# Splitting the second layer's weights and activations into fp16 pairs under power-of-two scales instead of four-byte pairs

**Trace summary.** The page is one execution under the profiler, slowest core; times in us unless marked ns, Lnnn a source line. Parts: engine busy times, 40 slices in busy tenths (PEclk is TensorE's granted clock), DMA queues, the critical chain, the costliest instruction groups (busy, mean ns, idle before and its releaser), DMA issues.

```text
span 2612.0 us, 45334 instructions
## 1 busy us (share of the span) xinstructions
PE 2586.0 (99%) x14594; PEld 2089.3 (80%) x14594; DVE 2176.3 (83%) x6161; ACT 980.6 (38%) x1946; POOL 12.8 (0%) x20
## 2 busy tenths in 40 slices
PE   7999999999999999999999999999999999999998
PEld 5888888888888888888888888888888888888886
DVE  8888888888888888888888888888888888888886
ACT  5333333333333333333333333333333333333333
POOL 1000000000000000000000000000000000000000
PEclk8999999999999999999999999999999999999999
DMA  4111111111111111111111111111111111111110
GB/s 155 43 50 44 46 42 47 47 46 42 47 47 46 42 45 49 46 42 46 48 46 42 45 49 46 42 45 50 46 42 44 50 46 42 43 51 46 42 50 17
DMA packets 58318, 124.72 MB, mean 48 GB/s; under 512 B 6384, under 2 KB 22784, under 8 KB 58304
## 3 DMA queue, kind: packets, MB, share of 16 engines
q1 hardware_dynamic: 58048, 123.76, 14.3%
q0 software_dynamic: 256, 0.79, 0.1%
HBM read 90.97 MB, written 33.55 MB: 48 GB/s over the span
## 4 chain that ended last, share of the span: by engine, by line
PE 98%; DVE 1%; DMA 0%; issue 0%; ACT 0%; SPq 0%; DVEq 0%
PE h_ps L305 14%; PE h_ps L306 14%; PE h_ps L311 14%; PE y_ps L305 9%; PE y_ps L311 9%; PE y_ps L306 9%; PE l_ps L305 5%; PE l_ps L306 5%; PE l_ps L311 5%; PE gz_ps L320 2%; PE gz_ps L327 2%; PE gz_ps L321 2%; PE adj_ps L343 1%; PE l_ps L375 1%; PE gx_ps L320 1%; PE l_ps L372 1%
## 5 line engine op out<-in xcount | busy, mean ns | idle before, releaser
L305 PE MATMUL h_ps<-w_hi,gxT_hi 128*128 128x512 f32 x1024 | 417.9, 408 | 0.7 <-DVE w_lo L860 0.7
L305 PE MATMUL y_ps<-w_hi,gzT_hi 128*128 128x512 f32 x1024 | 415.5, 406 | 0.1
L306 PE MATMUL h_ps<-w_lo,gxT_hi 128*128 128x512 f32 x1024 | 406.5, 397 | 0.0
L306 PE MATMUL y_ps<-w_lo,gzT_hi 128*128 128x512 f32 x1024 | 406.0, 396 | 0.0
L797 DVE SCALAR_TENSOR_TENSOR h<-h_ps,dn,b_all 128x512 f32<-128x512 f32 x256 | 192.2, 751 | 158.2 <-PE h_ps L311 151.3
L311 PE MATMUL y_ps<-w_hi,gzT_lo 128*128 128x512 f32 x1024 | 291.9, 407 | 0.0
L311 PE MATMUL h_ps<-w_hi,gxT_lo 128*128 128x512 f32 x1024 | 281.8, 397 | 0.0
L509 ACT ACTIVATE gzT_hi<-gz_ps 128x512 fp32r<-128x512 f32 x256 | 153.2, 599 | 289.2 <-PE gz_ps L327 280.0
L484 ACT ACTIVATE h<-h 128x512 f32<-128x512 f32 x128 | 80.9, 632 | 442.9 <-DVE h L797 442.9
L305 PEld LDWEIGHTS h_ps<-w_hi,gxT_hi 128*128 128x128 f32 x1024 | 193.5, 189 | 54.5 <-issue 1.1
L311 PEld LDWEIGHTS h_ps<-w_hi,gxT_lo 128*128 128x128 f32 x1024 | 193.4, 189 | 47.4
(11 more groups left out here) (107 smaller groups left out, 4974.0 us busy)
## 6 DMA issues: line engine op xcount, KB each, us to landing
x_in<-in_x_pair SPq DMA_DIRECT2D x128, 512.0 KB, 3.6
out<-y_out SPq DMA_DIRECT2D x128, 256.0 KB, 2.0
adj_in<-in_adj_pair SPq DMA_DIRECT2D x128, 128.0 KB, 2.1
stage_a<-in_W0T SPq DMA_DIRECT2D x4, 512.0 KB, 6.6
stage_b<-in_W1T SPq DMA_DIRECT2D x4, 512.0 KB, 9.7
stage_a<-in_W2T SPq DMA_DIRECT2D x4, 512.0 KB, 7.6
b_all<-in_b POOLq DMA_DIRECT2D x1, 512.0 KB, 6.7
b_all<-in_b POOLq DMA_DIRECT2D x1, 256.0 KB, 7.2
```

The source lines that it names most:

```text
L305: nc.tensor.matmul(ps[:, :], hi[:, k * P:(k + 1) * P], w_hi[k], start=(first and k == 0), stop=False)
L306: nc.tensor.matmul(ps[:, :], hi[:, k * P:(k + 1) * P], w_lo[k], start=False, stop=False)
```

**Starting point.**

| | before |
|---|---|
| time, median of 3 executions | 2613.64 us (2613.07 to 2613.9) |
| span of the profiled execution | 2612.0 us |
| TensorE matmuls | 14594, mean granted clock 0.996 |
| busy share of TensorE, VectorE, ScalarE | 99%, 83%, 38% |
| `h_ps<-w_hi,gxT_hi`, `h_ps<-w_lo,gxT_hi`, `h_ps<-w_hi,gxT_lo` | 1024 matmuls of 512 columns each |
| `y_ps<-w_hi,gzT_hi`, `y_ps<-w_lo,gzT_hi`, `y_ps<-w_hi,gzT_lo` | 1024 matmuls of 512 columns each |
| weight load of 128x128, four-byte / fp16 | mean 189 / 99 ns |

**Computes.**

```python
# layer 0
agg = einsum('bij,bjf->bif', adj, x) / maximum(deg, EPS)
x = layernorm(x + relu(einsum('bnf,of->bno', concatenate([x, agg], 2), W)))
# layer 1: hypergraph_conv(x, adj, W, b) = D^-1 H B^-1 H^T (x @ W.T) + b,  G = H B^-1 H^T
h = relu(hypergraph_conv(x, adj, W1, b1))
h = layer_norm(h, gamma, beta)
y = hypergraph_conv(h, adj, W2, b2) + x
out = layernorm(x + y)
```

**Patch.** The split parts of W1, W2, `gxT` and `gzT` become fp16. The activations' parts are scaled by 8 (from their sum that carries 256 x 256) as they leave PSUM. The weights' parts are scaled by a power of two found on the chip: VectorE takes the maximum of the absolute values over the staged weights (for W2 times gamma), TensorE spreads it to all partitions by a product of ones with a diagonal, and VectorE cuts it to its exponent and inverts it. The inverse scales go into the node scale, which becomes two numbers. The splitting of W1 and W2 waits for these scales, so its place in the orders of ScalarE and VectorE moves.

```diff
-        w1_hi = sb("w1_hi", [P, KD, DH], F32R)
+        w1_hi = sb("w1_hi", [P, KD, DH], F16)
-        gxT_hi = sb("gxT_hi", [P, D], F32R)
+        gxT_hi = sb("gxT_hi", [P, D], F16)
...
+            def spread_max(n):
+                pe.wait_ge(diag_done, n + 1)
...
+                nc.tensor.matmul(gz_ps[n][:, 0:P], ones[:, :], max_diag[:, n, :], start=True, stop=True).then_inc(
+                    spread_done, 1)
...
             make_G(0)
             transpose_adj(0)
             layer0(0)
+            spread_max(0)
             make_G(1)
             aggregate_x1(0, 0)
             transpose_adj(1)
             layer1_w1(0)
+            spread_max(1)
...
-                nc.scalar.activation(gxT_hi[:, :], gx_ps[:, :], ACT.Identity).then_inc(gxT_hi_done, 1)
+                nc.scalar.activation(gxT_hi[:, :], gx_ps[:, :], ACT.Identity, scale=AGG_SCALE / PART_SCALE ** 2).then_inc(
+                    gxT_hi_done, 1)
...
-                nc.vector.tensor_tensor(gxT_lo[:, :], gx_ps[:, :], gxT_hi[:, :].bitcast(F32),
-                                        ALU.subtract).then_inc(gxT_lo_done, 1)
+                nc.vector.scalar_tensor_tensor(out=gxT_lo[:, :], in0=gx_ps[:, :], scalar=AGG_SCALE / PART_SCALE ** 2,
+                                               in1=gxT_hi[:, :], op0=ALU.mult, op1=ALU.subtract).then_inc(
+                    gxT_lo_done, 1)
...
+            def weight_scale(n):
+                dve.wait_ge(spread_done, n + 1)
+                nc.vector.reduce_max(top[:, n:n + 1], gz_ps[n][:, 0:P], axis=AX_X).then_inc(top_found, 1)
...
+                nc.vector.tensor_scalar(top_floor[:, n:n + 1].bitcast(I32), top[:, n:n + 1].bitcast(I32), 0x7F800000,
+                                        None, ALU.bitwise_and).then_inc(top_floored, 1)
...
+                nc.vector.reciprocal(top_inv[:, n:n + 1], top_floor[:, n:n + 1]).then_inc(top_inverted, 1)
+                nc.vector.tensor_scalar_mul(unscale[:, n:n + 1], top_floor[:, n:n + 1],
+                                            1.0 / (WEIGHT_TOP * AGG_SCALE)).then_inc(unscaled, 1)
...
+                nc.vector.tensor_scalar_mul(w_scale[:, n:n + 1], top_inv[:, n:n + 1], WEIGHT_TOP).then_inc(w_scaled, 1)
+            def w1_top():
+                for j in range(PIECES):
+                    dve.wait_ge(w1_loaded[j], 16)
+                nc.vector.reduce_max(col_max[:, 0:1], stage_b[:, :, :].rearrange("p k n -> p (k n)"), axis=AX_X,
+                                     apply_absolute_value=True).then_inc(col_top_done, 1)
+            def w2_top():
+                for j in range(PIECES):
+                    dve.wait_ge(w2_loaded[j], 16)
+                nc.vector.reduce_max(col_max[:, 2:2 + KH], stage_a[:, :, :], axis=AX_X,
+                                     apply_absolute_value=True).then_inc(col_max_done, 1)
...
             xw_low(0)
-            weights_low(W1_AT, W1_AT + 1)
+            w1_top()
+            spread_top(0)
             residual0(0, 0)
             stats0(0)
             degrees(0)
             dve.wait_ge(st0_done, 1)
             aggregate0()
-            weights_low(W1_AT + 1, W1_AT + 2)
+            weight_scale(0)
             normalise_x1(0, 0)
-            weights_low(W1_AT + 2, W1_AT + 3)
             x1_low(0, 0)
-            node_scale(0, 0)
             node_bias_scale(0, 0)
             copy_G(1, 1)
-            weights_low(W1_AT + 3, W2_AT)
+            weights_low(W1_AT, W2_AT)
             gxT_low(0)
             xT_low(1, 1)
             adjT_low(1)
+            w2_top()
+            spread_top(1)
+            weight_scale(1)
+            w2_columns()
+            node_scale(0, 0)
             weights_low(W2_AT, W2_AT + KH // 2)
```

More of the change, by code:

```diff
@@ L36 @@
 F16 = mybir.dt.float16
+I32 = mybir.dt.int32
 AX_X = mybir.AxisListType.X
@@ L42 @@
 TINY = 1.1754944e-38
+WEIGHT_TOP = 256.0
+AGG_SCALE = 8.0
+MAX_FLOOR = 2.0 ** -100
 def later(g, n):
@@ L81, in two_layer_graph_kernel @@
         w0_lo = sb("w0_lo", [P, K0, D], F32R)
-        w1_hi = sb("w1_hi", [P, KD, DH], F32R)
-        w1_lo = sb("w1_lo", [P, KD, DH], F32R)
-        w2_hi = sb("w2_hi", [P, KH, D], F32R)
-        w2_lo = sb("w2_lo", [P, KH, D], F32R)
+        w1_hi = sb("w1_hi", [P, KD, DH], F16)
+        w1_lo = sb("w1_lo", [P, KD, DH], F16)
+        w2_hi = sb("w2_hi", [P, KH, D], F16)
+        w2_lo = sb("w2_lo", [P, KH, D], F16)
+        col_max = sb("col_max", [P, 2 + KH])
+        gamma_abs = sb("gamma_abs", [P, KH])
+        max_diag = sb("max_diag", [P, 2, P])
+        top = sb("top", [P, 2])
+        top_floor = sb("top_floor", [P, 2])
+        top_inv = sb("top_inv", [P, 2])
+        w_scale = sb("w_scale", [P, 2])
+        w2_scale = sb("w2_scale", [P, KH])
+        unscale = sb("unscale", [P, 2])
         stage_a = sb("stage_a", [P, K0, D])
@@ L112, in two_layer_graph_kernel @@
         dcol = sb("dcol", [P, 3])
-        dn = sb("dn", [P, 2, 2])
+        dn = sb("dn", [P, 2, 3])
         xT_hi = sb("xT_hi", [P, D], F32R)
@@ L121, in two_layer_graph_kernel @@
         x1_lo = sb("x1_lo", [P, D], F16)
-        gxT_hi = sb("gxT_hi", [P, D], F32R)
-        gxT_lo = sb("gxT_lo", [P, D], F32R)
+        gxT_hi = sb("gxT_hi", [P, D], F16)
+        gxT_lo = sb("gxT_lo", [P, D], F16)
         h = sb("h", [P, DH])
@@ L127, in two_layer_graph_kernel @@
         z_lo = sb("z_lo", [P, DH], F16)
-        gzT_hi = sb("gzT_hi", [P, DH], F32R)
-        gzT_lo = sb("gzT_lo", [P, DH], F32R)
+        gzT_hi = sb("gzT_hi", [P, DH], F16)
+        gzT_lo = sb("gzT_lo", [P, DH], F16)
         bias_y = sb("bias_y", [P, D])
@@ L164, in two_layer_graph_kernel @@
         w_hi_done, w_lo_done = sem("w_hi_done"), sem("w_lo_done")
+        col_max_done, gamma_abs_done, gamma_max_done, col_top_done, diag_done, spread_done = (
+            sem("col_max_done"), sem("gamma_abs_done"), sem("gamma_max_done"), sem("col_top_done"),
+            sem("diag_done"), sem("spread_done"))
+        top_found, top_guarded, top_floored, top_inverted, w_scaled, w2_scaled, unscaled = (
+            sem("top_found"), sem("top_guarded"), sem("top_floored"), sem("top_inverted"),
+            sem("w_scaled"), sem("w2_scaled"), sem("unscaled"))
         v_multiplied, v_added = sem("v_multiplied"), sem("v_added")
@@ L208, in two_layer_graph_kernel @@
             ks = slice(j * KD // PIECES, (j + 1) * KD // PIECES)
-            parts.append((stage_b[:, ks, :], w1_hi[:, ks, :], w1_lo[:, ks, :], None, w1_loaded[j]))
+            parts.append((stage_b[:, ks, :], w1_hi[:, ks, :], w1_lo[:, ks, :], w_scale[:, 0:1], w1_loaded[j]))
         for k in range(KH):
-            parts.append((stage_a[:, k, :], w2_hi[:, k, :], w2_lo[:, k, :], k, w2_loaded[k * PIECES // KH]))
+            parts.append((stage_a[:, k, :], w2_hi[:, k, :], w2_lo[:, k, :], w2_scale[:, k:k + 1],
+                          w2_loaded[k * PIECES // KH]))
         v_terms = stage_b[:, :, :].rearrange("p k (h n) -> p (k h) n", n=D)
@@ L410, in aggregate_z @@
                         pe.wait_ge(gzT_lo_done[n], g)
+                    else:
+                        pe.wait_ge(top_found, n + 1)
                     cols = slice(n * BANK, (n + 1) * BANK)
@@ L415, in aggregate_z @@
                     lo_by_G(gz_ps[n], z_lo[:, cols], p).then_inc(gz_ready[n], 1)
+            def spread_max(n):
+                pe.wait_ge(diag_done, n + 1)
+                if n == 0:
+                    pe.wait_ge(G_lo_done, 1)
+                    pe.wait_ge(dsum_done, 1)
+                nc.tensor.matmul(gz_ps[n][:, 0:P], ones[:, :], max_diag[:, n, :], start=True, stop=True).then_inc(
+                    spread_done, 1)
             def spread_v():
@@ L508, in gzT_high @@
                     c = slice(n * BANK, (n + 1) * BANK)
-                    nc.scalar.activation(gzT_hi[:, c], gz_ps[n][:, :], ACT.Identity).then_inc(gzT_hi_done[n], 1)
+                    nc.scalar.activation(gzT_hi[:, c], gz_ps[n][:, :], ACT.Identity, scale=AGG_SCALE / PART_SCALE ** 2).then_inc(
+                        gzT_hi_done[n], 1)
             def root0(g):
@@ L565, in weights_high @@
                 for n in range(first, end):
-                    source, hi, _, k, loaded = parts[n]
+                    source, hi, _, scale, loaded = parts[n]
                     act.wait_ge(loaded, 16)
+                    if n == W1_AT:
+                        act.wait_ge(w_scaled, 1)
                     if n == W2_AT:
-                        act.wait_ge(scales_loaded, 16)
-                    if k is None:
+                        act.wait_ge(w2_scaled, 1)
+                    if scale is None:
                         nc.scalar.activation(hi, source, ACT.Identity).then_inc(w_hi_done, 1)
                     else:
-                        nc.scalar.activation(hi, source, ACT.Identity, scale=scales[:, 0, k:k + 1]).then_inc(w_hi_done, 1)
+                        nc.scalar.activation(hi, source, ACT.Identity, scale=scale).then_inc(w_hi_done, 1)
             act.wait_ge(consts, 5)
@@ L580, in _ @@
```

(69 more changed lines are left out.)

**Forecast.** The prediction took TensorE to bound the kernel, at 98% of the chain that ended last. It summed 2613.6 - 108 (products) + 10 (start) to about 2516 us and predicted 2515, with 2490 to 2545 to hold 8 times in 10.

**Effect.** Faster: a run takes 4.6% less time than it did.

The changed kernel took 2494.09 us (median of 4, 2493.06 to 2494.59), against 2613.36 us for the kernel before (median of 4): 119.3 us less. The ratio is 0.954, with a 95% interval of 0.9526 to 0.9553.

A forecast was written before the change was run, and what follows sets the result against it.

The forecast's parts named there:

- Saving of 13 to 18 ns per product, 108 us in all: TensorE's 6144 products turned fp16: each starts 13 to 18 ns sooner, 80 to 110 us in all, most likely 108.
- The estimate of 216 ns for fp16: TensorE's fp16 products of 512 columns: about 216 ns if the excess stands once per instruction, 220 if it grows with columns.
- The start, 10 us in a range of 8 to 15: Before W1's and W2's splits: maxima, spreads, scalar chains and some lower-clock matmuls cost 8 to 15 us once, 10 likely.
- the estimate of 4.8: VectorE at the start: a maximum over 4096 columns costs about 4.8 us, by the split row's 1.21 us for 1024 columns.
- VectorE would not become the limit: VectorE in each graph: low parts hardly change length, and a period of 19.5 us still exceeds its 17.0 us.
- the 20.4 of the forecast: Time each graph takes in the kernel before, 20.4 us, of which VectorE was put busy for about 17.0 us.
- The other side: TensorE's 512-column products gain nothing from the narrower type, the start's extra work stays: about 2624 us; slower given 0.04.

**Why the prediction came out as it did.**

The forecast was 2515 us, in a range of 2490 to 2545; 2494.1 came out, from 2613.4. The direction, the engine and the mechanism of the gain were right. The saving and the cost of the start were both put too small, and 17 us of the gain had no term at all.

**The main cause.** The narrower type makes TensorE, which bounds the kernel, start its 6144 changed products sooner. With the start, the order and the small new tiles as after the change but the parts four bytes wide, the kernel took 2612.4 us; with fp16 parts 2494.1. The type is worth 118.3 us. Of these, 102 us lie in the distance between products (232.4 to 215.8 ns, times 6144). The other 16 us lie almost all where a four-byte product by W2 began behind a short matmul: with W1 alone in fp16 50.1 us were won, with W2 added 68.2 more, for the same number of products. Each run changed the type of both operands of a product together, so which of them matters was not separated. The fp16 parts also take less memory, by the shapes of the four weight tiles 32 KB a partition, and so move the tiles behind them. Layer 0, which stays four-byte, shows no effect of that: its products start 232.4 ns apart with the wide parts and 232.5 with the narrow ones.

The whole, as differences to the kernel before in the same group of runs:

| step | time against before | of it this step |
|---|---|---|
| tiles moved by reserving the small tiles | -16.9 us | -16.9 |
| + maxima, scales and the new order at the start | -2.3 us | +14.6 |
| + W1 and `gxT` in fp16 | -52.4 us | -50.1 |
| + W2 and `gzT` in fp16: the change | -119.3 us | -66.9 |

The last step is 66.9 us here and 68.2 as a difference of the two times, since the kernel before took 2613.4 us in the one group and 2614.7 in the other.

- **Saving of 13 to 18 ns per product, 108 us in all: too small in sum, a little too large per product.** The type gave 118 us. Per product it gave 16.6 ns (232.4 to 215.8) and not the 17.6 that make up 108 us. The 18.2 between the kernels before and after (234.0 to 215.8) hold 1.6 ns that come from the tiles' places. The estimate of 216 ns for fp16, from 55 ns at 128 columns and an excess that stands once per instruction, was exact: the trace has 55.8 and 215.8 ns, both 2.5 ns over the columns at 2.4 GHz. By the Trainium skill, page "TensorE: Matmul & The Clock Gate", section "Back-to-back issue gap", isolated matmuls of N columns start N / 2.4 + 2.5 ns apart at the full clock, and a stream with a weight load before each runs at about 81 ns for 128 columns and 131 for 512. The trace has such a load before each matmul (14598 of each) and still agrees with the first formula at both widths, not with the figures for a stream. What the sum left out are the places behind short matmuls, 16 us. They show in the kernel before: the four products behind the aggregation of x1 took 1.19 us and the four others 1.10, of which 0.06 us were lost time.
- **The tiles' places were in no term.** A change that reserves memory also moves what lies behind it. Here this gave 16.9 us, in products that the change doesn't touch as well: with the small tiles reserved and nothing else changed, the kernel took 2597.9 us against 2614.8. Without it the changed kernel would have been some 2511 us by this sum (2494.1 + 16.9), an estimate and near the forecast.
- **The start, 10 us in a range of 8 to 15: the likely value was too small.** With constant scales and the splits where they stood the kernel took 2479.8 us, so the start costs 14.3. The maxima were sized well (4.42 us each against the estimate of 4.8). What was missed is that W2's maximum and its chain of scalars stand on VectorE ahead of the read of `h_ps`. So layer 0 of the second graph waited until 45.31 us, where it had begun at 32.85 before, and TensorE was idle for 5.7 us. Its next products ran at the lower of the two clock levels, 1.2 GHz (granted clock 0.50 from 45.3 to 50.5 us): 0.43 us and not 0.23 apart. How the 14 us divide between waits and clock was not measured.
- **VectorE would not become the limit: right.** It is busy for 17.2 us of each graph's 19.05 (before it was 17.0 of 20.1; the 20.4 of the forecast were the whole span over 128), the low parts kept their 675 ns, and TensorE stayed 98% of the chain that ended last.
- **The other side, that 512 columns gain nothing from the type because columns set their distance: right that columns set it, wrong in its result.** With four-byte products cut to 256, 320, 384 and 448 columns the distance fell in proportion, 0.45 to 0.47 ns a column, so the columns do set it; but a four-byte column costs 0.457 ns (234.0 / 512) and an fp16 column 0.417 ((215.8 - 55.8) / 384). Why a four-byte column costs more stays open.

The forecast was 21 us too high. The tiles' places make 17 us of it and the places behind short matmuls 16. The other way go the saving per product (102 us and not 108) and the start (14 and not 10), 6 and 4 us. These terms add up to 23 and not 21, within what differences across groups of runs leave open. That the sum comes within 4 us once the tiles' places are set aside is in part luck, as the other three errors nearly cancel.

**What to carry to other kernels.**

Where TensorE is 98% of the chain that ended last, compare the distances between starts of its products by type and width, at the full clock, and look apart at the first product behind each run of short matmuls; busy times and mean durations don't show it. An estimate for a steady loop should be the difference of two periods times the graphs, and the work ahead of the loop a term of its own. When a change adds tiles, test it against a kernel that only reserves them: a per cent can come from there.

**What the runs showed of the hardware.**

- The distance between four-byte products of 512 columns depends on where the tiles lie. In the kernel before it was 227 to 238 ns, 234.0 in the mean; with the tiles some 1.2 KB further on it was 225 to 241 ns, 232.2 in the mean. The distance of fp16 products was 215.8 ns in each of the three kernels that have them. Which of the moved tiles matters, and why, stays open; it wasn't tried.
- A four-byte weight load of 128x128 has a record of 189 ns, an fp16 one of 98. Behind 256 columns of four-byte matmul, which took less than 120 ns, the longer one didn't delay its product. Behind the last short matmul of two runs of them, of 128 and of 130 columns, it may be the cause of most of the 0.13 us a graph that W2's products had beyond W1's. The places are shown by the runs; the load as their cause is not shown, and against it stands that W1's first four-byte product behind a transpose of 128 columns lost nothing. By the Trainium skill, page "TensorE: Matmul & The Clock Gate", section "Weight-path perf modes — Fast Weight Load (FWL) and DoubleRow", loads of 128 weights whose type isn't FP32 take a faster path. The two records agree with that, if the four-byte type, which the trace calls f32, counts as FP32.
- The record of a four-byte matmul behind fp16 ones begins too early. In the kernel after, the first product of layer 0 is shown like this (timeline, TensorE):

```profile
1500.72 1.03 PE L308 MATMUL h_ps<-w_hi,gxT_lo 128*128 128x512 f16 x4
1501.39 0.58 PE L302 MATMUL h_ps<-w_hi,xT_hi 128*128 128x512 f32 x1
1501.82 0.39 PE L303 MATMUL h_ps<-w_lo,xT_hi 128*128 128x512 f32 x1
```

Four fp16 distances from 1500.72 end at 1501.58, and one four-byte distance later it is 1501.82: nothing was lost. But the record starts at 1501.39 and lasts 0.58 us. It makes the mean of `h_ps<-w_hi,xT_hi` 446 ns, where it was 399 before, and the group's busy time 24 us longer. Taken for a cost of changing types, it would have been a false lead.
